# Three edits in one kernel: order of VectorE's work in global attention, loads of value windows in quarters, a tail in 16-bit passes

## The chip, the core and the metric

One core of a Trainium2 chip runs the whole program once. The time is the device time of one execution in microseconds (us); the figure for a kernel is the median of its runs. The kernel before took 5636.32 us.

## What is computed

An image batch `x` of shape (2, 64, 64, 256) goes through four layers:

```
L0  h = x + proj(neighbourhood_attention_7x7(layernorm(x)))        8 heads of 32
    x = h + fc2(gelu(fc1(layernorm(h))))                           hidden 1024, exact gelu
L1  Fourier mixing: 2D real FFT, block-diagonal complex MLP, softshrink, inverse, residual
L2  as L0 with a 3x3 neighbourhood, arsinh norm, hidden 512
L3  group norm, softmax attention over all 4096 tokens of an image (4 heads of 64), projection, residual
```

All arithmetic has to be close to fp32. The kernel gets that from 16-bit matmuls by splitting a tensor into a high part (rounded to 16 bits) and a low part (what the rounding left), and adding high x high, high x low and low x high: three 16-bit passes.

## The kernel before

The program is a chain of phases with a barrier of all engines between two of them: `front_phase` f0 (norm and QKV), `local_attention_phase` l0, `tail_phase` t0, three Fourier phases, f2, l2, t2, statistics, f3, `global_attention_phase` ga, `tail_phase` t3. In a phase each engine has its own instruction list, written out by hand in loops, and semaphores are the only thing that ties them. A wait on one engine holds up everything behind it on that engine. All DMAs named here are issued by SyncE, in the order of its list.

**Local attention** (`local_attention_phase`, L846 on, run as l0 with 7x7 and as l2 with 3x3). Work goes by heads: `n` counts 16 of them (2 images x 8 heads), two heads (u = 0, 1) form a pair, and a head has 32 patches of 8x16 pixels. Per patch TensorE makes scores `sc` (L985, L987), ScalarE the exponential `p32`, TensorE transposes it to `pt` (L993), ScalarE rounds it to `p_hi` (L1044), VectorE takes the low part `p_lo` (L1068), and TensorE multiplies both with the patch's value window (L1009, L1012). Queries and keys of a head come by `load_head` (8 DMAs, L919 and L922) into two buffers. The value windows `vwin[x]` belong to a group of four heads: one small DMA per patch and chunk of the window (L934), 96 per group in l0 (32 patches x 3 chunks), 64 in l2 (2 chunks). TensorE waits for them by quarters of the patches. SyncE stores a finished head (L946), then loads the head after next, then, at certain heads, half of the windows of a later group (48 or 32 DMAs).

**Tail** (`tail_phase`, L1131 on). Sixteen groups of 512 tokens. For each group: transposes of the attention output (`turn_in`), ScalarE copies them to `aT`, `project` multiplies with the projection weights, VectorE adds the residual (`first_stage`) and normalises, `turn_norm` transposes the normalised tile `xn`, then a first layer of eight hidden tiles (`fp`, 16-bit passes, L1356) with gelu on ScalarE (`hT`, L1418), and a second layer in two halves (`op`, fp32, L1308). The next group's input side is woven into this: its transposes follow the hidden tile 0, its projection tile 1, and `turn_norm` stands between the two halves of the second layer. GpSimd adds the biases to the residuals (`res`, `res2`, L1263, 128x1024) and takes the low part of `xT` (L1283).

**Global attention** (`global_attention_phase`, L462 on). 8 heads (over both images) x 8 blocks of 512 queries = 64 blocks; a block has 16 steps `kp` of 256 keys. In a step TensorE makes scores `st` for the step three ahead (L626, L628), two halves of the row maxima for the next block (`mx`, L610) and the value products of this step (L646 to L650). ScalarE makes two exponentials (`p32` and `p_hi`, 128x1024 each), and VectorE and GpSimd share the low parts `p_lo = p32 - p_hi` (VectorE L755, GpSimd L594), 128x512 each; in every fourth step GpSimd does both. They take turns: GpSimd's subtraction of a step waits for VectorE's of the step before, and VectorE's for GpSimd's of the same step. VectorE also reduces both halves of the maxima (L736), turns them to columns after step 7 (L740 to L742), copies the row form to `q_hm` after step 9 (L747), and divides at the end of a block (L773, L776).

Of the kernel before, what the change touches and what calls it, by code (L numbers as in the profile page):

```python
# [20 lines left out]
F16 = mybir.dt.float16  # L21
# [5 lines left out]
P = 128  # L27
# [434 lines left out]
def global_attention_phase(nc, name, qk, v, ident, out, heads, scale):  # L462
# [16 lines left out]
    COL_STEP, ROW_STEP, COPY_STEP = 7, 8, 9  # L479
# [24 lines left out]
    with Phase(nc, name) as ph:  # L504
# [190 lines left out]
        def _(act):  # L695
# [15 lines left out]
            for kp in range(LEAD):  # L711
                whole(0, kp)
                high(kp)
            whole(0, LEAD)
            for j in blocks_of(act):
                for kp in range(LEAD, KP + LEAD):
                    high(kp)
                    whole(j * KP, kp + 1)
# [4 lines left out]
                               ACT.Copy).then_inc(sums_out, 1)  # L723

        @block.vector
        def _(dve):
# [18 lines left out]
            def rows_to_q(mj, u, q0):  # L745
                dve.wait_ge(rows_ready, mj + 1)
                dve.tensor_copy(q_hm[u][hd:P, bass.ds(q0, GT)], row_ps[hd:P, :]).then_inc(q_ready, 1)  # L747

# [9 lines left out]
            def attend(a, j, u, qb, u_next, q_next):  # L758
# [35 lines left out]
            rows_to_q(0, 0, 0)  # L794
# [4 lines left out]
            with dve.Fori(0, HEADS // 2) as a:  # L799
                for u in range(2):  # L800
                    with dve.Fori(0, QB - 1) as qb:
                        attend(a, a * (2 * QB) + u * QB + qb, u, qb, u, (qb + 1) * GT)
                    attend(a, a * (2 * QB) + u * QB + QB - 1, u, QB - 1, 1 - u, 0)
# [42 lines left out]
def local_attention_phase(nc, name, qk, v, ident, masks, out, heads, k, scale):  # L846
# [15 lines left out]
    PARTS = 4  # L862
    TWO = 2
# [6 lines left out]
    with Phase(nc, name) as ph:  # L870
# [20 lines left out]
        consts = ph.sem("consts")  # L891
        head_loaded = ph.sems("head_loaded", 2)
# [16 lines left out]
        CONSTS = 1 + SB + NHG  # L909

        @block.sync
        def _(sp):
# [23 lines left out]

            load_head(0, 0)
            sp.dma_start(idt[:, :], ident).then_inc(consts_in, 16)
            sp.dma_start(mask[:, :, :], masks.rearrange("v p n -> p v n").bitcast(BF16)).then_inc(consts_in, 16)
            sp.wait_ge(consts, CONSTS)  # L940
            load_v(0, 0)
            load_head(1, 1)
            for n in range(B * heads):
# [4 lines left out]

                if n + 2 <= B * heads:
                    load_head(n + 2, u)  # L950

                for half in range(2):
                    last = n - half
                    parts = range(half * PARTS // 2, (half + 1) * PARTS // 2)
                    if last == 0:
                        for x in range(1, NHG):
# [1073 lines left out]
```

## Time and profile before

| | us |
|---|---|
| median of 3 runs | 5636.32 |
| lowest, highest | 5630.84, 5640.19 |
| profiled execution, its own time | 5643.39 |
| its span, first to last instruction | 5641.5 |

In the profile a stage is a stretch of the span: l0 from 240 to 877, t0 from 883 to 1392, l2 from 2137 to 2635, ga's loop from 3329 to 5529. An engine's busy time in a stretch counts its instructions; a matmul's duration reaches over the start of the next one, so durations of single matmuls are longer than their spacing. The granted clock is 1.00 at 2.4 GHz and 0.50 at 1.2 GHz.

### The profile page before, as it was taken

How to read it: one execution, taken by the hardware profiler on the slowest of the kernel's cores; microseconds unless marked ns; L12 is line 12 of the kernel's file. 1: busy time of each engine (PE TensorE's matmuls, PEld its weight loads, DVE VectorE, ACT ScalarE, POOL GpSimd, SP SyncE). 2: the span in 40 equal slices, each digit the busy share in tenths (PEclk: the TensorE clock that was granted, in tenths of full speed). 3: DMA queues.
4: the chain of work that ended last, by engine and by line, in shares of the span. 5: the costliest groups of instructions: out<-in, count | busy, mean ns of one | idle time of the engine just before them, and what ended most of it. 6: DMA issues, size and time to landing. Idle time of an engine off the chain costs nothing. (4 is left out here: it accounts for less than half of the span.)

```text
span 5641.5 us, 143623 instructions
## 1 busy us (share of the span) xinstructions
PE 4714.4 (84%) x48485; PEld 3114.0 (55%) x48485; DVE 3655.5 (65%) x7064; ACT 3772.6 (67%) x5790; POOL 2394.1 (42%) x3014
## 2 busy tenths in 40 slices
PE   6567887998684565787995879999999999999997
PEld 4355665776351343565673536665666666666665
DVE  5567883121211555786443678888888888888883
ACT  5467884442120674787672549998999899989993
POOL 4322222221000342333332736666666666666664
PEclk9788998999677777898996979999999999999999
DMA  4445443111536334554224740101010101010105
GB/s 138 142 105 117 104 87 84 48 55 56 143 64 177 121 119 107 126 118 111 75 74 123 239 102 0 39 0 39 0 39 0 39 0 39 0 39 0 38 0 190
DMA packets 561343, 436.80 MB, mean 77 GB/s; under 512 B 225947, under 2 KB 541469, under 8 KB 548893
## 3 DMA queue, kind: packets, MB, share of 16 engines
q1 hardware_dynamic: 561053, 432.94, 29.8%
q8 instruction: 181, 2.97, 0.2%
q14 instruction: 109, 0.89, 0.1%
HBM read 273.11 MB, written 159.74 MB: 77 GB/s over the span
## 5 line engine op out<-in xcount | busy, mean ns | idle before, releaser
L594 POOL TENSOR_TENSOR ga_p_lo<-ga_p,ga_p_hi 128x512 f16<-128x512 f32 x1281 | 1461.4, 1158 | 804.8 <-DVE ga_p_lo L755 728.1
L736 DVE TENSOR_REDUCE ga_part_max<-ga_mx 128x1 f32<-128x512 f32 x2096 | 1378.0, 686 | 170.5 <-PE ga_mx L610 158.5
L705 ACT ACTIVATE ga_p<-ga_st 128x1024 f32<-128x1024 f32 x1027 | 1051.7, 1024 | 243.5 <-PE ga_st L628 183.6
L708 ACT ACTIVATE ga_p_hi<-ga_st 128x1024 f16<-128x1024 f32 x1026 | 1044.9, 1018 | 0.8 <-issue 0.8
L610 PE MATMUL ga_mx<-ga_k_hh,ga_q_hl 128*128 128x512 f16 x2096 | 808.2, 386 | 72.8 <-DVE ga_part_max L736 44.6
L648 PE MATMUL ga_o_ps<-ga_v,ga_p_hi 128*128 128x64 f16 x8192 | 861.4, 195 | 1.3 <-issue 1.3
L646 PE MATMUL ga_o_ps<-ga_v,ga_p_hi 128*128 128x65 f16 x8192 | 859.1, 193 | 0.0
L650 PE MATMUL ga_o_ps<-ga_v,ga_p_lo 128*128 128x65 f16 x8192 | 856.8, 192 | 0.0
L646 PEld LDWEIGHTS ga_o_ps<-ga_v,ga_p_hi 128*128 128x128 f16 x8192 | 761.3, 96 | 95.0 <-issue 12.3
L626 PE MATMUL ga_st<-ga_q_hl,ga_k_hh 128*128 (+1 forms) x2054 | 781.6, 381 | 12.1 <-issue 11.0
L648 PEld LDWEIGHTS ga_o_ps<-ga_v,ga_p_hi 128*128 128x128 f16 x8192 | 760.4, 97 | 55.5 <-issue 2.9
L628 PE MATMUL ga_st<-ga_q_hm,ga_k_lc 128*128 (+1 forms) x2054 | 781.8, 381 | 2.3 <-issue 2.3
L650 PEld LDWEIGHTS ga_o_ps<-ga_v,ga_p_lo 128*128 128x128 f16 x8192 | 762.1, 99 | 0.0
L1044 ACT ACTIVATE l_ph<-l_pt 110x384 f16<-110x384 f32 (+1 forms) x1024 | 449.8, 439 | 240.2 <-PE l_pt L993 225.7
L755 DVE TENSOR_TENSOR ga_p_lo<-ga_p,ga_p_hi 128x512 f16<-128x512 f32 x769 | 530.7, 690 | 82.2 <-POOL ga_p_lo L594 56.0
L993 PE MATMUL l_pt<-l_ident,l_p 128*110 128x128 f32 (+1 forms) x2560 | 500.5, 296 | 49.5 <-DVE l_pl L1068 21.5
L1103 POOL TENSOR_SCALAR l_bias<-l_neg_max 128x1 f32<-128x1 f32 x1028 | 197.7, 192 | 808.4 <-DVE l_neg_max L1063 795.1
L1068 DVE TENSOR_TENSOR l_pl<-l_pt,l_ph 110x384 f16<-110x384 f32 (+1 forms) x1024 | 498.0, 486 | 65.1 <-ACT l_ph L1044 57.6
L1063 DVE TENSOR_REDUCE l_neg_max<-l_sc 128x1 f32<-128x308 f32 (+1 forms) x1028 | 412.5, 402 | 180.8 <-PE l_sc L987 172.0
L610 PEld LDWEIGHTS ga_mx<-ga_k_hh,ga_q_hl 128*128 (+1 forms) x2096 | 203.2, 97 | 525.5 <-DVE ga_part_max L736 360.4
L1039 ACT ACTIVATE l_p<-l_sc,l_bias 128x308 f32<-128x308 f32 (+1 forms) x1024 | 474.8, 465 | 2.5 <-issue 0.9
L985 PE MATMUL l_sc<-l_k,l_q 128*128 128x308 f16 (+1 forms) x1030 | 295.7, 287 | 158.8 <-DMA l_k<-qk_local 89.4
(194 smaller groups left out, 8363.9 us busy)
## 6 DMA issues: line engine op xcount, KB each, us to landing
l_q<-qk_local SPq DMA_DIRECT2D x136, 256.0 KB, 5.4
l_k<-qk_local SPq DMA_DIRECT2D x136, 256.0 KB, 7.6
qk_local<-f_qks SPq DMA_DIRECT2D x128, 256.0 KB, 2.8
v_local<-f_vs SPq DMA_DIRECT2D x32, 520.0 KB, 3.2
att_local<-l_o SPq DMA_DIRECT2D x32, 512.0 KB, 5.2
t_a<-att_local SPq DMA_DIRECT2D x32, 512.0 KB
x<-t_y SPq DMA_DIRECT2D x128, 128.0 KB
f_x<-x SPq DMA_DIRECT2D x32, 512.0 KB, 4.1
```

What stands on the lines that cost most here:

```text
L594: pool.tensor_tensor(p_lo[kp % RING][:, h, :], p32[kp % RING][:, h, :], p_hi[kp % RING][:, h, :], ALU.subtract).then_inc(low_pool, 1)
L610: pe.matmul(mx[x][:, :], q_hl[u][:, bass.ds(q0 + tq * P, P)], k_hh[u][:, (2 * c + x) * 512:(2 * c + x + 1) * 512], start=True, stop=True). ...
L626: pe.matmul(st[kp % ST][:, h, :], k_hh[u][:, keys], q_hl[u][:, bass.ds(q0, GT)], start=True, stop=False)
L628: last = pe.matmul(st[kp % ST][:, h, :], k_lc[u][:, keys], q_hm[u][:, bass.ds(q0, GT)], start=False, stop=True)
L646: pe.matmul(o, hi, vt[u][:, kt, 0:hd + 1], start=(kt == 0 and tq == 0), stop=done, skip_group_check=True)
L648: pe.matmul(o[:, 0:hd], hi, vt[u][:, kt, hd + 1:vw], start=False, stop=done, skip_group_check=True)
L650: last = pe.matmul(o, lo, vt[u][:, kt, 0:hd + 1], start=False, stop=done, skip_group_check=True)
L705: act.activation(p32[kp % RING][:, :, :], st[kp % ST][:, :, :], ACT.Exp, scale=exp_scale)
L708: act.activation(p_hi[kp % RING][:, :, :], st[kp % ST][:, :, :], ACT.Exp, scale=exp_scale).then_inc(exp_done, 1)
L736: dve.tensor_reduce(part_max[:, k // KC, part:part + 1], mx[x][:, :], AX.X, ALU.max).then_inc(mx_read, 1)
L755: dve.tensor_tensor(p_lo[kp % RING][:, h, :], p32[kp % RING][:, h, :], p_hi[kp % RING][:, h, :], ALU.subtract).then_inc(low_dve, 1)
L993: last = pe.transpose(pt[n % 2][0:ck, ch * P:(ch + 1) * P], p32[n % SB][:, ch * ck:(ch + 1) * ck], idt[:, :])
```

## The change

1. Global attention, VectorE: both maxima of a step are reduced before the step's subtraction. The row copy goes from VectorE (after step 9) to ScalarE (between the two exponentials at step 12).
2. Local attention, SyncE: the windows of a later group are loaded by quarters, one behind each head. At the start SyncE waits only until the windows' edges are zeroed, and the loads of head 1 stand between the two halves of the first group's windows, with one quarter of the second group behind them.
3. The first tail (t0) is built by a new function, `split_tail_phase`. It is `tail_phase` with the projection and the second layer in three 16-bit passes instead of fp32, and what that needs: ScalarE copies the attention input twice (`aT`, `aT_hi`), GpSimd takes `aT_lo`, VectorE splits every hidden tile into `hT_hi` and `hT_lo`, and the weights of both layers are split before the loop. The projection follows hidden tile 3 instead of 1. The other two tails stay as they were.

```diff
@@ global attention @@
-    COL_STEP, ROW_STEP, COPY_STEP = 7, 8, 9
+    COL_STEP, ROW_STEP, COPY_STEP = 7, 8, 12
@@ scalar @@
+            def rows_to_q(mj, u, q0):
+                act.wait_ge(rows_ready, mj + 1)
+                act.activation(q_hm[u][hd:P, bass.ds(q0, GT)], row_ps[hd:P, :], ACT.Copy).then_inc(q_ready, 1)
...
+                    high(kp)
+                    if kp == COPY_STEP:
+                        rows_to_q(j + 1, u_next, q_next)
+                    whole(j * KP, kp + 1)
@@ vector @@
                     n, k = unit_of(kp)
-                    reduce_half((j + n) * UNITS, k, 0)
+                    for x in range(2):
+                        reduce_half((j + n) * UNITS, k, x)
                     if kp + 1 < KP:
                         low(j, kp + 1)
                     else:
                         low(j + 1, 0)
-                    reduce_half((j + n) * UNITS, k, 1)
-                    if kp == COPY_STEP:
-                        rows_to_q(j + 1, u_next, q_next)
@@ local attention, sync @@
+            def load_part(n):
+                group, part = (n + 1) // HG + 1, (n + 1) % HG
+                if group < B * NHG:
+                    load_v(group // NHG, group % NHG, [part])
...
-            sp.wait_ge(consts, CONSTS)
-            load_v(0, 0)
+            sp.wait_ge(v_zeroed, NHG)
+            for part in range(2):
+                load_v(0, 0, [part])
             load_head(1, 1)
+            for part in range(2, PARTS):
+                load_v(0, 0, [part])
+            load_part(-1)
             for n in range(B * heads):
...
-                for half in range(2):
-                    last = n - half
-                    parts = range(half * PARTS // 2, (half + 1) * PARTS // 2)
...
+                load_part(n)
@@ split_tail_phase, tensor @@
+            def project(i, u):
...
+                        for n, (ap, wpart, c) in enumerate((*parts, c) for parts in (HH, HL, LH) for c in range(CH)):
+                            if (half, t, n) == (0, 0, 2 * CH):
+                                pe.wait_ge(at_lo, CH * (g + 1))
...
+            def second(g, half):
+                for c in range(FT):
+                    if half == 0:
+                        pe.wait_ge(h_split, FT * g + c + 1)
+                    for t in range(2):
+                        for n, (hp, wpart) in enumerate((HH, HL, LH)):
...
@@ split_tail_phase, gpsimd, one group @@
+                if more:
+                    residual(i + u, 1 - u)
...
+                        pool.tensor_tensor(xT_lo[:, c, :], xT[:, c, :], xT_hi[:, c, :],
+                                           ALU.subtract).then_inc(xt_lo, 1)
+                if mlp and more:
+                    low_in(2 * i + u + 1)
...
+                    add_bias(res2, y[u], b2s, res2_ready)
@@ split_tail_phase, vector @@
+            def split_hidden(g, m):
+                dve.wait_ge(h_ready, FT * g + m + 1)
+                dve.tensor_scalar(hT_hi[:, m, :], hT[:, m, :], OPERAND_SCALE, None, ALU.mult).then_inc(h_hi, 1)
+                dve.wait_ge(h_hi, FT * g + m + 1)
+                dve.scalar_tensor_tensor(hT_lo[:, m, :], hT[:, m, :], OPERAND_SCALE, hT_hi[:, m, :],
+                                         ALU.mult, ALU.subtract).then_inc(h_split, 1)
...
+                for m in range(PROJECT_AT):
+                    split_hidden(g, m)
+                if more:
+                    first_stage(i + u, 1 - u)
+                for m in range(PROJECT_AT, FT):
+                    split_hidden(g, m)
+                if more:
+                    second_stage(i + u, 1 - u)
```

SyncE's list at the start of l0, around the loads of head 1 (`l_q`, `l_k`), before:

```order
L934 DMA l_v<-v_local 110x1x260 x2
L934 DMA l_v<-v_local 88x1x260
L919 DMA l_q<-qk_local 32x4096 x4
L922 DMA l_k<-qk_local 32x4096 x4
L946 DMA att_local<-l_o 128x32x32
```

and after the change:

```order
L942 DMA l_v<-v_local 110x1x260 x2
L942 DMA l_v<-v_local 88x1x260
L927 DMA l_q<-qk_local 32x4096 x4
L930 DMA l_k<-qk_local 32x4096 x4
L942 DMA l_v<-v_local 110x1x260 x2
```

Before, head 1 stood behind all 96 windows and right ahead of the first store; now 48 windows stand ahead of it and 48, and 24 of the second group, behind it.

VectorE's list in a block of ga, first step and the start of the second (`ga_part_max` are the maxima, `ga_p_lo` the subtraction), before:

```order
L736 TENSOR_REDUCE ga_part_max<-ga_mx 128x1
L752 ISA
L754 ISA
L755 TENSOR_TENSOR ga_p_lo<-ga_p_1,ga_p_hi 128x512
L734 REGISTER_ALU
L736 TENSOR_REDUCE ga_part_max<-ga_mx 128x1
```

and after the change:

```order
L749 TENSOR_REDUCE ga_part_max<-ga_mx 128x1
L747 REGISTER_ALU
L749 TENSOR_REDUCE ga_part_max<-ga_mx 128x1
L761 ISA
L763 ISA
L764 TENSOR_TENSOR ga_p_lo<-ga_p_1,ga_p_hi 128x512
```

The second reduction of a step has moved ahead of its subtraction; the number of instructions between two subtractions is the same.

## Rows read from the trace of the kernel before

**Rows 1.** Busy us (and count) by stage: PE, PEld, DVE, ACT, POOL; clock, DMA share, GB/s.

```profile
240.00:877.00 637.00, 492.87 (x5638) 365.66 (x5638) 496.24 (x1288) 465.26 (x1157) 150.16 (x642) 0.88 0.47 103
2137.00:2635.00 498.00, 369.64 (x4102) 274.03 (x4102) 369.86 (x1288) 369.87 (x1157) 150.22 (x642) 0.87 0.53 114
3329.00:5529.00 2200.00, 2144.08 (x30975) 1345.28 (x30973) 1934.64 (x3200) 2001.55 (x2111) 1460.26 (x1280) 1.00 0.09 18
```

**Rows 2.** SyncE in order of time, l0: start, us, line, DMAs issued.

```profile
254.78 71.45 SPq L934 DMA_DIRECT2D l_v<-v_local  x96
326.27 1.85 SPq L919 DMA_DIRECT2D l_q<-qk_local  x4
...
354.81 37.95 SPq L934 DMA_DIRECT2D l_v<-v_local  x48
...
439.00 5.17 SPq L919 DMA_DIRECT2D l_q<-qk_local  x4
...
813.82 0.40 SPq L946 DMA_DIRECT2D att_local<-l_o  x1
...
876.52 0.40 SPq L946 DMA_DIRECT2D att_local<-l_o  x1
```

**Rows 3.** TensorE in order of time, l0; in brackets idle us before and releaser.

```profile
338.74 0.44 PE L985 MATMUL l_sc<-l_k,l_q 128*128 128x308 f16 x1 [5.93 <-DMA l_k<-qk_local]
454.26 0.44 PE L985 MATMUL l_sc<-l_k,l_q 128*128 128x308 f16 x1 [15.15 <-DMA l_k<-qk_local]
```

**Rows 4.** VectorE in order of time, start of l0.

```profile
245.97 3.52 DVE L1056 MEMSET l_v<- 128x4160 uint32 x1 [0.81 <-issue]
```

**Rows 5.** SyncE and TensorE in order of time, l2.

```profile
2151.64 50.91 SPq L934 DMA_DIRECT2D l_v<-v_local  x64
2214.54 0.33 PE L985 MATMUL l_sc<-l_k,l_q 128*128 128x180 f16 x1 [6.64 <-DMA l_k<-qk_local]
2585.53 0.40 SPq L946 DMA_DIRECT2D att_local<-l_o  x1
...
2634.30 0.40 SPq L946 DMA_DIRECT2D att_local<-l_o  x1
```

**Rows 6.** TensorE in order of time, t0, one group (1037.03 to 1066.40).

```profile
1037.03 0.59 PE L1356 MATMUL t_fp<-t_xT_hi,t_w_hi 128*128 128x512 f16 x2
...
1059.49 7.07 PE L1308 MATMUL t_op<-t_w,t_hT 128*128 128x256 f32 x32
1066.40 0.59 PE L1356 MATMUL t_fp<-t_xT_hi,t_w_hi 128*128 128x512 f16 x2
```

**Rows 7.** TensorE in order of time, f0: eighteen 16-bit matmuls between these starts.

```profile
123.44 0.38 PE L303 MATMUL f_mm<-f_w_hi,f_xT_hi 128*128 128x256 f16 x2
...
125.41 0.59 PE L293 MATMUL f_mm<-f_xT_hi,f_w_hi 128*128 128x512 f16 x2
```

**Rows 8.** Lines L442 and L443, VectorE: ns shortest/median/longest, first and last start.

```profile
L442 DVE CAST f_vs<-f_vlin x96: 428/430/1431, 27.9 to 3263.5; 128x512 f16<-128x512 f32 x96
L443 DVE TENSOR_TENSOR f_vs<-f_vlin,f_vs x96: 691/693/1564, 29.1 to 3264.0; 128x512 f16<-128x512 f32 x96
```

**Rows 9.** GpSimd in order of time, t0, in the group of rows 6.

```profile
1049.03 2.35 POOL L1263 TENSOR_TENSOR t_res<-t_x,t_bp 128x1024 f32<-128x1024 f32 x1 [8.66 <-DMA t_x<-in_x]
```

**Rows 10.** VectorE and GpSimd in order of time, ga, steps 9 to 12.

```profile
4005.22 0.69 DVE L755 TENSOR_TENSOR ga_p_lo<-ga_p,ga_p_hi 128x512 f16<-128x512 f32 x1
...
4009.42 0.69 DVE L755 TENSOR_TENSOR ga_p_lo<-ga_p,ga_p_hi 128x512 f16<-128x512 f32 x1 [0.26 <-POOL ga_p_lo L594]
4010.19 1.16 POOL L594 TENSOR_TENSOR ga_p_lo<-ga_p,ga_p_hi 128x512 f16<-128x512 f32 x1 [0.80 <-DVE ga_p_lo L755]
4011.38 0.69 DVE L755 TENSOR_TENSOR ga_p_lo<-ga_p,ga_p_hi 128x512 f16<-128x512 f32 x1
```

**Rows 11.** TensorE in t2: a row in order of time, and its ten us.

```profile
2753.85 1.09 PE L1297 MATMUL t_tp<-t_ident,t_xn 128*128 128x128 f32 x8 [1.93 <-DVE t_xn L1471]
2750.00:2760.00 10.00, 8.07 (x38) 6.65 (x37) 2.78 (x4) 7.16 (x9) 3.75 (x3) 0.83 0.17 49
```

More of the change, by code:

```diff
@@ L709, in high, with attend @@
                                scale=exp_scale).then_inc(exp_done, 1)
[L711 to L715, printed above, removed]
+            def rows_to_q(mj, u, q0):
+                act.wait_ge(rows_ready, mj + 1)
+                act.activation(q_hm[u][hd:P, bass.ds(q0, GT)], row_ps[hd:P, :], ACT.Copy).then_inc(q_ready, 1)
+            def attend(j, u_next, q_next):
                 for kp in range(LEAD, KP + LEAD):
                     high(kp)
+                    if kp == COPY_STEP:
+                        rows_to_q(j + 1, u_next, q_next)
                     whole(j * KP, kp + 1)
@@ L723, in _ @@
                                ACT.Copy).then_inc(sums_out, 1)
+            rows_to_q(0, 0, 0)
+            for kp in range(LEAD):
+                whole(0, kp)
+                high(kp)
+            whole(0, LEAD)
+            with act.Fori(0, HEADS // 2) as a:
+                for u in range(2):
+                    with act.Fori(0, QB - 1) as qb:
+                        attend(a * (2 * QB) + u * QB + qb, u, (qb + 1) * GT)
+                    attend(a * (2 * QB) + u * QB + QB - 1, 1 - u, 0)
         @block.vector
@@ L743, in max_to_cols @@
                                          ALU.mult, ALU.subtract).then_inc(cols_ready, 1)
-            def rows_to_q(mj, u, q0):
-                dve.wait_ge(rows_ready, mj + 1)
-                dve.tensor_copy(q_hm[u][hd:P, bass.ds(q0, GT)], row_ps[hd:P, :]).then_inc(q_ready, 1)
             def low(j, kp):
@@ L756, in low, with attend @@
                                       ALU.subtract).then_inc(low_dve, 1)
-            def attend(a, j, u, qb, u_next, q_next):
+            def attend(a, j, u, qb):
                 steps = Chain(dve, dve_steps, 2 + OWN * j)
@@ L793, in _ @@
             max_to_cols(0, Chain(dve, dve_steps, 0))
-            rows_to_q(0, 0, 0)
             for k in range(EARLY):
@@ L801, in _ @@
                     with dve.Fori(0, QB - 1) as qb:
-                        attend(a, a * (2 * QB) + u * QB + qb, u, qb, u, (qb + 1) * GT)
-                    attend(a, a * (2 * QB) + u * QB + QB - 1, u, QB - 1, 1 - u, 0)
+                        attend(a, a * (2 * QB) + u * QB + qb, u, qb)
+                    attend(a, a * (2 * QB) + u * QB + QB - 1, u, QB - 1)
 PATCHES = (H // PR) * (W // PC)
@@ L862, in local_attention_phase @@
     PARTS = 4
+    assert PARTS == HG
     TWO = 2
@@ L891, in local_attention_phase @@
         consts = ph.sem("consts")
+        v_zeroed = ph.sem("v_zeroed")
         head_loaded = ph.sems("head_loaded", 2)
@@ L908, in local_attention_phase @@
         PAIRS = HG // 2
-        CONSTS = 1 + SB + NHG
+        CONSTS = 1 + SB
         @block.sync
@@ L950, in _ @@
                     load_head(n + 2, u)
-                for half in range(2):
-                    last = n - half
-                    parts = range(half * PARTS // 2, (half + 1) * PARTS // 2)
-                    if last == 0:
-                        for x in range(1, NHG):
-                            load_v(0, x, parts)
-                    elif last > 0 and (last + 1) % HG == 0 and last + 1 + heads - HG < B * heads:
-                        load_v(last // heads + 1, last % heads // HG, parts)
+                load_part(n)
             for u in range(2):
@@ L1055, in _ @@
             for x in range(NHG):
-                dve.memset(vwin[x][:, NC - 1:PATCHES * NC:NC, :], 0.0).then_inc(consts, 1)
+                dve.memset(vwin[x][:, NC - 1:PATCHES * NC:NC, :], 0.0).then_inc(v_zeroed, 1)
             for x in range(SB):
@@ L1957, in build @@
     local_attention_phase(nc, "l0", qk_l, v_l, ident, a["masks7"], att_l, NHL, 7, HDL ** -0.5)
-    tail_phase(nc, "t0", "layer", att_l, x0, ident, a["w_proj0"], a["b_proj0"], x1, True,
+    split_tail_phase(nc, "t0", "layer", att_l, x0, ident, a["w_proj0"], a["b_proj0"], x1, True,
                a["g20"], a["be20"], a["w10"], a["b10"], a["w20"], a["b20"])
```

365 lines of the change are left out of this document (364 added, 1 removed).

## The prediction

> **What bounds the kernel now.** I first read the busy time of each engine by stage [rows 1]. The reader is to see three different states in it. In both local attention stages TensorE is busy for three quarters of the time at a granted clock of 0.88 and 0.87, no other engine does better, and the DMA engines are half idle: nobody is full, so something waits. In global attention TensorE is busy 2144 of 2200 us. For the local stages I then read SyncE's queue in order of time [rows 2] and TensorE's stretches that a DMA ended [rows 3]. SyncE issues the values' windows as 96 small transfers (0.74 us each), then 48 at a time (0.79 us each), and behind them stand the store of a head and the loads of the head after next. TensorE's 15.15 us at 454.26 is such a load: it was issued at 439.00, because the queue was full of value windows until then. So SyncE's issuing bounds the first twelve heads, and VectorE and ScalarE the last four, where a pair of heads takes 62.7 us (813.82 to 876.52). The first tail is bound by TensorE, which runs its group of 29.37 us without an idle row [rows 6]. Global attention is bound, as I read it, not by TensorE but by the alternation of GpSimd and VectorE over the subtractions [rows 10], below.
>
> **First local stage.** The same 384 transfers are issued, in 24s, one lot behind each head. Per head SyncE then needs 24 x 0.79 = 19.0 us for windows, about 5.2 + 1.8 us for a head's loads [rows 2] and 0.5 us for the store, together 26.5 us, or 53 us per pair against the 62.7 us that the computation takes. The queue no longer sets the pace. Start: SyncE now waits only for the two window memsets, which end at 249.5 [rows 4], not until 254.78: 5.3 us earlier. Head 1 stands ahead of the last 48 windows, which puts them back by 3.7 us, so the last window is issued at 324.7 instead of 326.2. TensorE would have begun head 1 at 338.74 - 5.93 = 332.8 had its load been there [rows 3]; it is there now, so head 1 begins at 331.3, a gain of 7.4 us. The store of head 1 came at 392.8 in this trace (354.81 + 37.95); now head 1 ends near 366. From there seven pairs at 62.7 us: 366 + 439 = 805 instead of 876.5, **71 us less**. The margin: head 2's load is issued at about 343 and landed 15.2 us after issue in the worst row (439.00 to 454.26), at 358; it is wanted at 331.3 + 27.5 = 358.8 (27.5 is half a pair less my estimate of 4 us for the turn from one pair to the next). A miss here costs 1 or 2 us once.
>
> **Second local stage.** The same with two thirds of the windows [rows 5]: 64 took 50.91 us, a pair of heads takes 48.8 us (2585.53 to 2634.30), SyncE needs 2 x (16 x 0.83 + 7.5) = 41.6 us for one (0.80 per window here, raised as in the first stage once loads run beside them). Start: 4.8 us earlier, and head 1 begins 2 us after its windows, near 2207 rather than at 2214.54. The first head's loads come some 2 us late here, since SyncE is free only at 2215. Head 1 ends near 2235, seven pairs more make 2577 instead of 2634: **56 us less**. I take 127 us for both; if a fifth of the stalls stays, it is 100.
>
> **First tail, TensorE's part.** A fp32 half of the second layer takes 6.91 us (1059.49 to 1066.40) [rows 6]; eighteen 16-bit matmuls of 256 columns take 1.97 us, 0.109 each [rows 7]. The new half has 48: 5.25 us. Two halves save 3.3 us; the projection (half as much fp32 work as one half, 3.45 us) becomes 24 matmuls, 2.6 us, and saves 0.8. TensorE alone would do a group in 25.2 us: 4.15 x 15 + 3.3 = 66 us less.
>
> **First tail, VectorE's part.** VectorE gets eight splittings of the hidden tile per group: a conversion like the CAST of the same shape, 0.43 us, and a subtraction like the TENSOR_TENSOR of the same shape, 0.69 us [rows 8], 1.17 us with the gaps. Both rows have maxima of 1.43 and 1.56 us: these are the ones that met a GpSimd instruction and stood until it ended. GpSimd now has 9.4 us of work in a group, two of it the 2.35 us bias additions. I follow the group from its first matmul. Two tiles of the first layer and the transposes between them end at 3.6, the activation and the two copies of the attention input's second piece at 5.6; GpSimd takes its low part (1.16 us, as in [rows 10]) until 6.8 and only then adds the second bias (it did so at 1.0 before) until 9.2. VectorE's third splitting stands until 9.2. Projection sum, statistics: 13.3. GpSimd's other addition starts when the next x has landed, 12.0 after the group's start (1037.03 to 1049.03) [rows 6, 9], and lasts to 14.35, which holds up the fourth splitting. Five splittings at 1.17 end at 20.2; the last 0.65 us of the first half end at 20.9 where TensorE alone would be done at 19.5; normalisation ends at 21.9; turn 0.9 and second half 5.25: 28.05. The group goes from 29.37 to 28.05, so 15 x 1.3 = 20 us, with 3 us more in the last group, less 3.5 to 4.5 us for splitting w2 before the loop can start: **19 us less**, not 66. What is late next is the transpose of the normalised tile, which waits for VectorE.
> A reason for more loss: TensorE now idles about 1 us at that place. In the second tail TensorE idled 1.93 us once before the same transpose [rows 11]; the ten us around it were granted 0.83, between the full 2.4 GHz and the half. The sum so far takes none of this. The Trainium skill (TensorE: Matmul & The Clock Gate, "What's actually happening") says that the slow clock is the default and only activity releases it, which speaks against a change that puts a stall into a stage that had none; by it the stage would fall to 1.2 GHz again and again, while the row shows that 1.9 us of idling cost part of ten us. Taken from the row, each group would lose up to 10 x 0.17 = 1.7 us, 25 us over fifteen groups, and the tail would end 6 us slower than before.
>
> **Global attention.** In the old order VectorE reduces one half, subtracts, reduces the other; now it reduces both, then subtracts. GpSimd's subtraction of a step waits for VectorE's of the step before, and the reverse: 4009.42, 4010.19, 4011.38, a round of 1.96 us, and 4.20 us over the step in which VectorE has none (4005.22 to 4009.42) [rows 10]. Four of these and eight rounds make 32.5 us. A block takes 2200 / 64 = 34.4 us; the other 1.9 us are the column maxima and the division, which VectorE does between two subtractions. In the round VectorE does a subtraction and two reductions in any order: the content between two subtractions is the same, and so is the round. The row copy (about 0.7 us) lay in the 4.2 us gap, which VectorE does not fill: taking it away gives nothing. On ScalarE it is at most the 0.95 us that an instruction there takes on average (2001.55 / 2111), 1 us in 34.4, where ScalarE is busy 91% [rows 1]; it has 3 us free, and the exponentials run more than a step ahead of GpSimd. So **0**. Bounds: TensorE's idle share allows 2200 - 2144 = 56 us less; the other side is the last rival below.
>
> **Sum.** The profiled execution took 5643.4 us (span 5641.5 and 1.9 around it). 5643 - 127 - 19 = 5497. It stood 7 us above the median of the runs, so against the 5636.3 I write 5490, which is 2.6% less. A measurement of this kernel tells about 0.2% from no change.
>
> **The rivals.**
> *The tail reaches TensorE's pace* (66 - 4 us instead of 19): 5448. For it speaks that TensorE was full there; against it the standing of VectorE behind GpSimd [rows 8].
> *The new order in global attention lets TensorE fill up*: 56 us more, 5434, or half, 5462. For it speak TensorE's short waits for the maxima; against it the round of 1.96 us, in which nothing gets shorter.
> *The clock falls in the tail* (25 us): 5515.
> *Quarters free only part*: the loads of a head still come late because windows and heads share the DMA engines (27 us back, 5517, or half of the gain, 5553). The DMA engines are half idle there [rows 1], which speaks against it.
> *The subtraction now waits for the second maximum*, and through it GpSimd and TensorE. The matmul for the second half is issued late in a step, so VectorE may stand where it could have subtracted. There are 12 such subtractions in a block, 768 in all: with 0.1 us each it is 77 us, 5567; from 0.19 us each the whole gain is gone, and at 0.25 the time is 5682, slower. By my reading VectorE reaches the subtraction about 0.1 us before GpSimd lets it, so it should not show.
> *A change that does nothing* would be 5636; with issues moved off a queue on which TensorE waits 15 us at a time I give it no share of its own.
>
> **How the numbers follow.** Forecast 0.47; tail at TensorE's pace 0.14; global attention gains 0.12; clock 0.07; quarters half as good 0.08; waiting for the second maximum 0.12, a quarter of which ends above 5647. The forecast's own range is 5470 to 5515. To hold 8 in 10 I go from 5430 to 5550, which leaves out half of the best case and the upper part of the last one. Faster by over 0.2%: 0.95; within 0.2%: 0.01; slower: 0.04.
>
> **What would show it.** After the change SyncE's queue should have lots of 24 and 16 windows with idle time ahead of each store, no wait of TensorE on a head's load above 3 us, and the first local stage should take 565 us, the second 440. The tail's group should take 28 us with TensorE waiting about 1 us for the normalised tile; 25 us would prove the sum on VectorE wrong. Global attention's 64 blocks should take 34.4 us each, with subtractions of VectorE 1.96 us apart. If they are more than 2.0 apart, the second maximum is what they wait for; if a block takes under 34 us, the alternation was not the bound.

## The result, and the profile after

The changed kernel takes 5578.62 us (median of 4 runs, 5568.41 to 5586.52), the kernel before 5633.58 (4 runs, 5618.97 to 5640.19): a ratio of 0.9905, with a 95% interval of 0.9879 to 0.9931. It is faster by 1.0%, 55 us where 146 were forecast; 5578.62 lies above the range on record. The profiled execution took 5586.5 us (before: 5643.4), so it stands for the whole difference.

I measure the stages from the same DMA issue of SyncE at either end.

| stretch | before, us | after, us | difference | forecast |
|---|---|---|---|---|
| l0, first issue to last store | 636.0 | 581.4 | -54.6 | -71 |
| t0, first load to the first load of the next stage | 509.0 | 478.6 | -30.4 | -19 |
| l2, first issue to last store | 496.4 | 453.7 | -42.7 | -56 |
| from the last front phase's first load to the row of the last three stores | 2566.8 | 2639.1 | +72.3 | 0 |

The remaining 1.5 us lie between these. Busy time in the stages after, which answers to [rows 1] (us; PE, PEld, DVE, ACT, POOL; clock, DMA share, GB/s):

```profile
241.00:823.00 582.00, 484.42 (x5638) 358.05 (x5638) 493.96 (x1288) 463.81 (x1157) 148.96 (x642) 0.91 0.51 113
2053.00:2507.00 454.00, 364.49 (x4102) 267.32 (x4102) 369.13 (x1288) 369.46 (x1157) 148.91 (x642) 0.90 0.59 125
3200.00:5470.00 2270.00, 2169.28 (x30945) 1334.06 (x30944) 1970.19 (x3132) 2033.82 (x2172) 1459.11 (x1279) 1.00 0.08 17
```

The local stages do the same work in less time. Global attention takes longer, and in it TensorE idles 101 of 2270 us, where it idled 56 of 2200. The question is what it waits for. First SyncE's queue in l0 of the changed kernel, which answers to [rows 2] and [rows 3]; behind it three rows of TensorE: the longest and the last of its waits for the windows of head 0, and the longest after them:

```profile
250.26 35.91 SPq L942 DMA_DIRECT2D l_v<-v_local  x48
286.21 1.85 SPq L927 DMA_DIRECT2D l_q<-qk_local  x4
...
289.96 57.19 SPq L942 DMA_DIRECT2D l_v<-v_local  x72
347.19 0.47 SPq L964 DMA_DIRECT2D att_local<-l_o  x1
...
375.41 0.47 SPq L964 DMA_DIRECT2D att_local<-l_o  x1
...
563.31 0.42 SPq L964 DMA_DIRECT2D att_local<-l_o  x1
...
822.65 0.40 SPq L964 DMA_DIRECT2D att_local<-l_o  x1
```

```profile
314.48 0.23 PE L1018 MATMUL l_ov<-l_v,l_ph 110*128 x1 [15.26 <-DMA l_v<-v_local]
332.88 0.23 PE L1018 MATMUL l_ov<-l_v,l_ph 110*128 x1 [9.38 <-DMA l_v<-v_local]
566.55 0.43 PE L994 MATMUL l_sc<-l_k,l_q 128*128 128x308 f16 x1 [4.52 <-issue]
```

No row names a head's load any more: the 15.15 us of [rows 3] are gone, and with them six shorter waits, 49.0 us in all. What is left is the start (44.9 us in four waits for the windows of head 0, before it was 42.8) and one 4.52 us stretch at the turn to the second image, which the kernel before has too:

```profile
608.71 0.44 PE L985 MATMUL l_sc<-l_k,l_q 128*128 128x308 f16 x1 [4.34 <-issue]
```

Global attention: VectorE and GpSimd of the changed kernel at the end of a block, which answers to [rows 10].

```profile
4015.33 0.69 DVE L764 TENSOR_TENSOR ga_p_lo<-ga_p,ga_p_hi 128x512 f16<-128x512 f32 x1 [0.19 <-POOL ga_p_lo L594]
4015.94 0.17 DVE L780 RECIPROCAL ga_rden<-ga_o_sum 128x4 f32<-128x4 f32 x1
4016.36 1.18 DVE L783 TENSOR_TENSOR ga_o<-ga_o_sum,ga_rden 128x256 f32 x1 [0.25 <-DVE ga_rden L780]
4017.46 1.27 DVE L749 TENSOR_REDUCE ga_part_max<-ga_mx 128x1 f32<-128x512 f32 x2
4018.66 0.67 DVE L764 TENSOR_TENSOR ga_p_lo<-ga_p,ga_p_hi 128x512 f16<-128x512 f32 x1
```

```profile
4016.10 1.16 POOL L594 TENSOR_TENSOR ga_p_lo<-ga_p,ga_p_hi 128x512 f16<-128x512 f32 x1 [0.81 <-DVE ga_p_lo L764]
```

The same place in the kernel before, where a maximum stood between the subtraction and the division:

```profile
4017.53 0.69 DVE L755 TENSOR_TENSOR ga_p_lo<-ga_p,ga_p_hi 128x512 f16<-128x512 f32 x1 [0.20 <-POOL ga_p_lo L594]
4018.14 0.68 DVE L736 TENSOR_REDUCE ga_part_max<-ga_mx 128x1 f32<-128x512 f32 x1
4018.74 0.17 DVE L773 RECIPROCAL ga_rden<-ga_o_sum 128x4 f32<-128x4 f32 x1
4019.17 0.57 DVE L776 TENSOR_TENSOR ga_o<-ga_o_sum,ga_rden 128x256 f32 x1 [0.26 <-DVE ga_rden L773]
4019.87 0.69 DVE L736 TENSOR_REDUCE ga_part_max<-ga_mx 128x1 f32<-128x512 f32 x1
4020.48 0.68 DVE L755 TENSOR_TENSOR ga_p_lo<-ga_p,ga_p_hi 128x512 f16<-128x512 f32 x1
```

The subtraction of VectorE releases GpSimd's own, which runs from 4016.10 to 4017.26. The division now comes at once behind the subtraction and ends at 4017.54, just after GpSimd; before it came one maximum later and stood less. The interval between the two subtractions is 3.33 us, before 2.95. Averaged over the loop it is 3.50 against 2.98, and the interval with the column maxima 3.32 against 2.74. The other intervals are what they were, 1.96 and 4.19 us in the median. The two make 64 x 1.09 = 70 of the 72.3 us. All executions of the conversion in the column maxima and of the division, before (L741, L776) and after (L754, L783): ns shortest/median/longest, first and last start.

```profile
L741 DVE TENSOR_SCALAR ga_max_cols<-ga_neg_max x65: 177/412/420, 3311.3 to 5512.7; 128x4 f16<-128x4 f32 x65
L776 DVE TENSOR_TENSOR ga_o<-ga_o_sum,ga_rden x64: 425/659/792, 3364.5 to 5529.6; 128x256 f32 x56, 128x256 f32<-128x256 f32 x8
```

```profile
L754 DVE TENSOR_SCALAR ga_max_cols<-ga_neg_max x65: 176/1140/1145, 3181.7 to 5455.5; 128x4 f16<-128x4 f32 x65
L783 DVE TENSOR_TENSOR ga_o<-ga_o_sum,ga_rden x64: 426/1266/1391, 3235.7 to 5473.1; 128x256 f32 x56, 128x256 f32<-128x256 f32 x8
```

The first tail, a group of the changed kernel (27.3 us, [rows 6] has 29.37), TensorE, VectorE and GpSimd:

```profile
1054.23 1.09 PE L1692 MATMUL t_tp<-t_ident,t_xn 128*128 128x128 f32 x8 [0.67 <-DVE t_xn L1902]
```

```profile
1039.96 2.72 DVE L1859 SCALAR_TENSOR_TENSOR t_hT_lo<-t_hT,t_hT_hi 128x512 f16<-128x512 f32 x1
...
1045.78 1.91 DVE L1857 TENSOR_SCALAR t_hT_hi<-t_hT 128x512 f16<-128x512 f32 x1
```

```profile
1039.60 2.54 POOL L1650 TENSOR_TENSOR t_res<-t_y,t_b 128x1024 f32<-128x1024 f32 x1
1045.05 2.35 POOL L1650 TENSOR_TENSOR t_res<-t_x,t_bp 128x1024 f32<-128x1024 f32 x1 [2.91 <-DMA t_x<-in_x]
```

Two splittings of VectorE stand beside GpSimd's bias additions, and TensorE waits 0.67 us for the normalised tile, where about 1 us was forecast.

### The profile page after: what moved, and what is told of

Its sections match the earlier page's. It is cut to its first block and busy times, and to the rows that moved or that the text cites. A ratio compares the mean times of both kernels' runs of the same rounds, so it can differ in the third digit from the quotient of the medians.

```text
span 5584.7 us, 145469 instructions
## 1 busy us (share of the span) xinstructions
PE 4677.5 (84%) x49125; PEld 3030.6 (54%) x49125; DVE 3887.4 (70%) x7259; ACT 3819.2 (68%) x5887; POOL 2429.7 (44%) x3046
## 5 line engine op out<-in xcount | busy, mean ns | idle before, releaser
L646 PE MATMUL ga_o_ps<-ga_v,ga_p_hi 128*128 128x65 f16 x8192 | 862.4, 193 | 28.5 <-DVE ga_p_lo L764 27.3
L1077 DVE TENSOR_TENSOR l_pl<-l_pt,l_ph 110x384 f16<-110x384 f32 (+1 forms) x1024 | 497.1, 485 | 56.0 <-ACT l_ph L1053 48.8
L1002 PEld LDWEIGHTS l_pt<-l_ident,l_p 128*110 128x110 f32 (+1 forms) x2560 | 275.8, 142 | 237.3 <-ACT l_p L1048 161.0
```

The costliest lines, as they stand in the source:

```text
L646: pe.matmul(o, hi, vt[u][:, kt, 0:hd + 1], start=(kt == 0 and tq == 0), stop=done, skip_group_check=True)
L1002: last = pe.transpose(pt[n % 2][0:ck, ch * P:(ch + 1) * P], p32[n % SB][:, ch * ck:(ch + 1) * ck], idt[:, :])
```

## The experiments

Each was timed in three rounds beside the kernel before. Ratios are to the kernel before of the same runs (5631 to 5636 us), with 95% intervals.

**The order alone, on the kernel before.**

```diff
-                    reduce_half((j + n) * UNITS, k, 0)
+                    for x in range(2):
+                        reduce_half((j + n) * UNITS, k, x)
                     low(...)
-                    reduce_half((j + n) * UNITS, k, 1)
```

> The kernel before with one edit: in every step of global attention VectorE takes both maxima and then subtracts; the row copy stays on VectorE. Local attention and the first tail are those of before. Theory (the small instructions stand behind GpSimd): the conversion of the column maxima and the division now follow directly on a subtraction of VectorE, just when GpSimd starts its own, and stand until that ends. In the changed kernel the two intervals that hold them grew by 0.58 and 0.51 us, so this kernel should be 64 x 1.09 = 70 us slower than before, about 5704, the plain rounds should stay at 1.96 and 4.20 us, and the two instructions should take 1.12 and 1.23 us on average instead of 0.41 and 0.63. Rival (the subtraction waits for the second maximum): also about 70 us slower, but with plain rounds above 2.0 us and the two instructions at their old length. Second rival (the copy on ScalarE costs the time): no change, 5634.

Measured: 5701.65 us, ratio 1.014 (1.0121 to 1.0159). Plain rounds 1.96, gaps 4.20, on average the interval with the column maxima 3.34 and that with the division 3.48 us; in the grouped rows:

```profile
L776 DVE TENSOR_TENSOR ga_o<-ga_o_sum,ga_rden 128x256 f32 x64 | 78.2, 1221 | 12.4 <-DVE ga_rden L773 11.8
L741 DVE TENSOR_SCALAR ga_max_cols<-ga_neg_max 128x4 f16<-128x4 f32 x65 | 73.0, 1124 | 2.2
```

The order alone makes the whole loss. The copy on ScalarE has no part in it, and no subtraction waits for a second maximum.

**The division directly behind the subtraction, the rest as before.**

```diff
                     else:
                         low(j + 1, 0)
+                        divide()
                     reduce_half((j + n) * UNITS, k, 1)
...
-                dve.wait_ge(sums_out, j + 1 + FREE)
-                (reciprocal and division)
```

> The kernel before with one edit: in the last step of a block of global attention, reciprocal and division come directly behind VectorE's subtraction, ahead of the second maximum instead of behind it. The work between two subtractions is the same, only its order differs. Theory (they stand behind GpSimd): the interval goes from 2.99 to about 3.5 us, 64 x 0.51 = 33 us slower, about 5667, and the division takes over 1.1 us instead of 0.63. Rival (only what lies between two subtractions counts, or the waiting for second maxima): no change, 5634.

Measured: 5664.92 us, ratio 1.0066 (1.0049 to 1.0083), 34 us more than before. The interval grew from 2.98 to 3.45 us on average with the same instructions in it, which excludes that only their sum counts. One expectation missed: the division takes 0.89 us on average, not over 1.1, since it starts later (the reciprocal waits 0.22 us for ScalarE's copy of the sums). GpSimd's subtraction lasts here until 4027.91, and the division ends at 4028.19, just behind it, all the same:

```profile
4025.99 0.69 DVE L755 TENSOR_TENSOR ga_p_lo<-ga_p,ga_p_hi 128x512 f16<-128x512 f32 x1 [0.20 <-POOL ga_p_lo L594]
4026.90 0.18 DVE L763 RECIPROCAL ga_rden<-ga_o_sum 128x4 f32<-128x4 f32 x1 [0.22 <-ACT ga_o_sum L722]
4027.34 0.85 DVE L766 TENSOR_TENSOR ga_o<-ga_o_sum,ga_rden 128x256 f32 x1 [0.26 <-DVE ga_rden L763]
...
4029.31 0.67 DVE L755 TENSOR_TENSOR ga_p_lo<-ga_p,ga_p_hi 128x512 f16<-128x512 f32 x1
```

**The old order in two of sixteen steps.**

```diff
+                    early = 1 if kp in (COL_STEP, KP - 1) else 2
-                    for x in range(2):
+                    for x in range(early):
                         reduce_half((j + n) * UNITS, k, x)
                     low(...)
+                    for x in range(early, 2):
+                        reduce_half((j + n) * UNITS, k, x)
```

> The changed kernel with one edit: in the two steps of a block that hold the column maxima and the division (steps 7 and 15 of 16) VectorE takes the order of before, one maximum, subtraction, second maximum; in the other fourteen both maxima come first. Theory (the small instructions stand behind GpSimd): the whole loss of global attention comes back, 72 us less than the changed kernel, about 5507. Rival (the subtraction waits for the second maximum in each of twelve steps): at most two twelfths come back, about 5567. If the copy on ScalarE costs, that part stays: more than 5507 by 64 us for each us that it holds up a block.

Measured: 5582.65 us, ratio 0.9922 (0.9906 to 0.9939): nothing came back, and my expectation failed. The two instructions have their old lengths (0.41 and 0.63 us on average), but the intervals are still 3.32 and 3.57 us. The trace shows why; VectorE around step 7:

```profile
4031.08 0.69 DVE L764 TENSOR_TENSOR ga_p_lo<-ga_p,ga_p_hi 128x512 f16<-128x512 f32 x1 [0.83 <-POOL ga_p_lo L594]
4031.69 0.68 DVE L749 TENSOR_REDUCE ga_part_max<-ga_mx 128x1 f32<-128x512 f32 x1
4032.40 0.19 DVE L753 TENSOR_REDUCE ga_neg_max<-ga_part_max 128x4 f32<-128x32 f32 x1
4032.62 0.42 DVE L754 TENSOR_SCALAR ga_max_cols<-ga_neg_max 128x4 f16<-128x4 f32 x1
4033.07 0.18 DVE L755 SCALAR_TENSOR_TENSOR ga_max_cols<-ga_neg_max,ga_max_cols 128x4 f16<-128x4 f32 x1
4033.19 1.29 DVE L749 TENSOR_REDUCE ga_part_max<-ga_mx 128x1 f32<-128x512 f32 x2
4034.40 0.68 DVE L764 TENSOR_TENSOR ga_p_lo<-ga_p,ga_p_hi 128x512 f16<-128x512 f32 x1
```

A step that ends with a maximum, followed by one that begins with two, has three between its subtractions: 0.6 us of work took the place of 0.7 us of standing. The kernel did not test what it was made for.

**Global attention as before, the other parts changed**, and **the old order in all steps with the copy on ScalarE.**

```diff
-                    for x in range(2):
-                        reduce_half((j + n) * UNITS, k, x)
+                    reduce_half((j + n) * UNITS, k, 0)
                     low(...)
+                    reduce_half((j + n) * UNITS, k, 1)
```

(In the first of the two kernels the row copy is back on VectorE after step 9 as well.)

> The changed kernel with the global attention of before (order and copy); the local stages and the first tail stay changed. By the stages of the two traces the local stages gave 54 and 43 us and the first tail 30: 5634 - 127 = 5507, the same as the kernel in which only steps 7 and 15 have the old order. A difference between the two would be the worth of the copy on ScalarE and of the order in the other fourteen steps: theory 0 within 6 us. Rival (the new parts disturb each other, so that the loss in global attention is not its own): this kernel stays above 5540.

> The changed kernel with the order of before in all sixteen steps (one maximum, subtraction, second maximum); the row copy stays on ScalarE. It differs from the kernel with the whole global attention of before, which took 5511, by the copy alone. Theory: the copy lay in a gap of VectorE and costs ScalarE 0.59 us where it has time: 5511 within 6 us. Rival (ScalarE, busy nine tenths, delays the exponentials): up to 64 x 0.59 = 38 us more, 5549.

Measured: 5511.25 us, ratio 0.9797 (0.978 to 0.9813), and 5503.52 us, ratio 0.9775 (0.9749 to 0.98). The loss comes back either way. Whether the copy on ScalarE gains some us stays open, since the intervals overlap; it costs nothing.

**The column maxima ahead of the subtraction**, in the new order.

```diff
                     for x in range(2):
                         reduce_half((j + n) * UNITS, k, x)
+                    if kp == COL_STEP:
+                        max_to_cols(j + 1, steps)
                     low(...)
-                    if kp == COL_STEP:
-                        max_to_cols(j + 1, steps)
```

> The changed kernel with one edit: in step 7 of a block the three instructions of the column maxima come ahead of VectorE's subtraction instead of behind it. Both maxima still come first in every step. What lay wrong in the last trial is avoided: there the return to the order of before put a third maximum between two subtractions (the intervals with the column maxima and the division stayed at 3.31 and 3.58 us although both instructions had their old lengths). Theory (what counts is how much VectorE does between two subtractions, and a small instruction stands if it comes while GpSimd subtracts): when the two maxima are over, 1.28 us behind the subtraction, GpSimd's 1.16 us are over too, so the conversion takes under 0.3 us instead of 1.12, the interval is 1.96 + 0.5 = about 2.45 us instead of 3.32, and the kernel gains 64 x 0.87 = 56 us, about 5523. Rival (waiting for the second maximum in every step): no gain, 5579.

Measured: 5520.70 us, ratio 0.9798 (0.9775 to 0.9822). The conversion takes 0.17 us in place of 1.14:

```profile
4005.69 0.17 DVE L754 TENSOR_SCALAR ga_max_cols<-ga_neg_max 128x4 f16<-128x4 f32 x1
4005.90 0.18 DVE L755 SCALAR_TENSOR_TENSOR ga_max_cols<-ga_neg_max,ga_max_cols 128x4 f16<-128x4 f32 x1
```

The size came out (58 us against 56), the place not quite: it is the interval of 4.20 us ahead of step 8 that holds the column maxima now and is 4.65 long (on average from 4.22 to 4.74), while the one of 3.32 is back at 1.96. These two make 64 x 0.83 = 53 of the 58 us.

**GpSimd's double steps moved**, so that both small groups lie in a long interval.

```diff
-        return (1,) if kp % 4 != 3 else ()
+        return (1,) if kp % 4 != 1 else ()
```

(and the same in the function for GpSimd.)

> The changed kernel with one edit in global attention: the steps in which GpSimd does both halves of the low part are 1, 5, 9 and 13 of a block, not 3, 7, 11 and 15. The division (behind step 15) and the column maxima (behind step 7) then lie in an interval of 4.20 us, in which VectorE has four maxima and one subtraction, 3.3 us, and 0.9 us free. Theory (the block is the sum of these intervals, and those with small instructions are longer than 1.96): 1.36 + 1.54 us less per block if the small instructions fit, then TensorE's 2144 us in 2200 become the bound: about 56 us under the block of before, near 5450. If a small instruction stands until all three subtractions of GpSimd are done (3.4 us), two intervals grow from 4.20 to about 6.5 us and the gain is 0.6 x 64 less, or none: 5540 to 5580. Rival (waiting for the second maximum): no change, 5579.

Measured: 5527.15 us, ratio 0.9814 (0.9788 to 0.9841). 51 us came back, where the expectation had about 5450, or 5540 to 5580 in its worse case; neither came out. The intervals with the division and the column maxima are 4.72 and 5.46 us on average. The plain rounds are 2.03 us in the median here and 2.02 on average, in the changed kernel 1.96 and 1.97; at eight of them a block that takes some 20 us, and what makes them longer no run shows. At the column maxima, VectorE beside three subtractions of GpSimd in a row (4215.99 to 4219.38):

```profile
4215.83 0.18 DVE L753 TENSOR_REDUCE ga_neg_max<-ga_part_max 128x4 f32<-128x32 f32 x1
4216.04 1.14 DVE L754 TENSOR_SCALAR ga_max_cols<-ga_neg_max 128x4 f16<-128x4 f32 x1
4217.22 1.07 DVE L755 SCALAR_TENSOR_TENSOR ga_max_cols<-ga_neg_max,ga_max_cols 128x4 f16<-128x4 f32 x1
```

Each of two instructions stands through one subtraction of GpSimd; none stood through all three (3.39 us).

**Division one step later as well.**

```diff
                     for x in range(2):
                         reduce_half((j + n) * UNITS, k, x)
+                    if kp == 0:
+                        divide(j, steps, *last)
+                    if kp == COL_STEP:
+                        max_to_cols(j + 1, steps)
                     low(...)
...
-                (column maxima behind the subtraction of step 7; reciprocal and division behind step 15)
```

> The changed kernel with the small instructions moved in VectorE's order of global attention: both maxima first in every step, the column maxima ahead of the subtraction of step 7, and reciprocal and division in step 0 of the next block, behind its two maxima and ahead of its subtraction. Theory (small instructions cost only their own length once GpSimd's subtraction is over): the column maxima cost 0.45 us more than a plain round, as in the kernel with them ahead, and the division 0.17 + 0.16 + 0.28 = 0.6 to 0.75 us instead of 1.5; against the kernel with the column maxima ahead (5521) that is 64 x 0.8 = 51 us less, about 5470. If TensorE's own pace of 2.03 us per step holds instead, the block cannot fall under 32.6 us and the kernel not under 5460. Rival (the division also gains by coming late because ScalarE's copy is ready only then, and now waits elsewhere): above 5500.

Measured: 5482.82 us, ratio 0.973 (0.9711 to 0.9748). The division takes 0.43 us, its interval 2.82 us on average instead of 3.47: 64 x 0.65 = 42 us, of which 38 show against the kernel with the column maxima ahead. I had expected 51, from 0.8 a block.

**The second bias first, and both bias additions moved, in the first tail.**

```diff
-                if more:
-                    residual(i + u, 1 - u)
                 (low part of the normalised input)
+                if more:
+                    residual(i + u, 1 - u)
-                if mlp and more:
-                    low_in(2 * i + u + 1)
                 (addition of the second bias)
+                if mlp and more:
+                    low_in(2 * i + u + 1)
```

(The first of the two kernels has only the lower half of this edit.)

> The changed kernel with one edit in the first tail: GpSimd adds the second bias ahead of the low part of the attention input of the next group, not behind it. In the trace of the changed kernel this addition runs from 1039.60 to 1042.14 and a subtraction of VectorE stands 2.72 us beside it; GpSimd is idle from 1058.95 to 1063.63, when VectorE has little to do. The addition can start when the last sum of the group before is done, near 1061.3, and ends at 1063.8, 0.2 us after the low part would have started. Theory (TensorE's wait of 0.67 us and VectorE's standing follow from that addition): VectorE gains 2.0 us per group, TensorE's waits for the normalised tile and for the hidden tile's low parts go, up to 1.3 us of 27.36, less 0.2 for the late low part: 15 x 1.1 = 16 us less, about 5563. Rival (VectorE's work alone makes it late): no change, 5579. Rival (the low part of the attention input is late, and with it the projection): up to 15 x 2.5 = 38 us more.

> The changed kernel with both bias additions of GpSimd in the first tail moved: first the low part of the normalised input, then the addition for x, then that of the second bias, then the low part of the next attention input. In the kernel that moved the second bias alone, a conversion of VectorE stood 2.58 us beside the addition for x, and TensorE still waited 0.68 and 0.23 us in a group of 26.87 us. Theory (these are what is left of GpSimd's hold on VectorE): the group falls to about 26.1 us, and the kernel is 0.75 x 15 = 11 us under that one, about 5555. Rival (the addition for x then pushes the low part behind it, and the projection waits): 5566 or more.

Measured: 5566.43 us, ratio 0.9877 (0.9852 to 0.9903), with a group of 26.87 us; and 5544.15 us, ratio 0.9848 (0.9829 to 0.9867), with one of 25.36. In the second TensorE has no idle row in the middle groups of the tail, and 25.36 is nearly the 25.2 us that the prediction gave for TensorE alone; I had expected 26.1. VectorE still stands beside GpSimd, but 0.8 to 1.0 us at a time and where nobody waits for it:

```profile
1010.82 1.40 DVE L1857 TENSOR_SCALAR t_hT_hi<-t_hT 128x512 f16<-128x512 f32 x1 [1.32 <-ACT t_hT L1828]
1012.26 1.53 DVE L1859 SCALAR_TENSOR_TENSOR t_hT_lo<-t_hT,t_hT_hi 128x512 f16<-128x512 f32 x1
```

**Local attention alone, on the kernel before.** The diff is the two hunks of the change in that function.

> The kernel before with one part of the change: local attention as changed (windows in quarters behind each head, head 1 ahead of the last windows, SyncE waits for the window memsets alone). Global attention and the first tail are those of before. Theory (the parts do not touch each other): the two stages give the 54 and 43 us that the trace of the changed kernel shows, 97 us less than before, about 5537. Rival (part of that came from the first tail or global attention starting at another moment): another sum. My term on record was 127 us, 5507.

Measured: 5535.55 us, ratio 0.9835 (0.9818 to 0.9851): 96 us less, the sum of the stages' 97. The parts add up.

**All of it: both bias additions and the small instructions at their new places.**

> Both of the last two edits together: the small instructions of global attention at their new places and both bias additions moved. Theory (the stages follow each other with a barrier between, so gains add): 5470 - 24 = about 5446. Rival (they share something): less than the sum of the two gains.

Measured: 5449.60 us, ratio 0.9675 (0.9656 to 0.9693): the best of all, 2.3% under the changed kernel (0.9675 / 0.9905). The two edits alone gave 96 and 34 us, together 129: they add.

## Why the prediction was wrong

**Global attention: the failed step.** It is 72 of the 89 us by which the change of the profiled execution (57) missed the 146. The forecast put this stage at nothing. The other terms make the rest: the local stages 16 and 13 us too much, the first tail 11 too little, 1.5 between the stages. "In the round VectorE does a subtraction and two reductions in any order: the content between two subtractions is the same, and so is the round." For the plain rounds this held to about 0.01 us (1.96 and 4.19 in the median). It fails for the two rounds of a block whose content includes instructions that stand beside GpSimd. Moving a maximum from behind the subtraction to ahead of it left them directly behind the release of GpSimd, and they stood its whole subtraction. I had read the mechanism off [rows 8] and used it for the tail, yet put the column maxima and the division down as "the other 1.9 us", a constant. In the kernel before they already took 0.41 and 0.66 us where their shortest was 0.18 and 0.43, which says that they stood there too. The order-only kernel shows the size, the two kernels with the small instructions elsewhere the cause.

The Trainium skill (SBUF — State Buffer, "Who interferes with whom") says that a conversion in a two-port mode and an operation with two inputs in SBUF block against a GpSimd instruction, that whichever starts first holds the ports for its whole length, and that a reduction does not contend. All of it agrees with these rows: 1.14 us for the conversion and 1.27 for the division, 0.18 for the reduction ahead of it. Read together with the order of the instructions it would have given the sign.

**The rival that named the right size was wrong.** "The subtraction now waits for the second maximum" gave 5567, 12 us from the result, by 0.1 us in each of 768 subtractions. No plain round grew (1.96 us in the median before, after and in the order-only kernel), so it did not happen. A time that fits is no evidence for its mechanism.

**First local stage, 16 us too much.** The mechanism held: SyncE's queue was the bound, and every wait on a head's load went. Two sizes were off. Head 1 was stored at 375.41, 134.2 us into the stage and not 125.5. The last window of its group came at 332.88 and its first scores at 336.03, 94.8 us into the stage, 4 us later than I had it; 2.4 of these are the windows (the 72 beside running loads took 0.79 us each, the 96 of [rows 2] had taken 0.74). From there to its last output it took 37 us, not the 35 of the forecast; why is open, but the granted clock was 0.64 in the first four of them. And the store stood 2 us more behind the windows:

```profile
336.03 0.42 PE L994 MATMUL l_sc<-l_k,l_q 128*128 128x308 f16 x1
```

```profile
372.85 0.40 POOL L1121 TENSOR_TENSOR l_o<-l_o_sum,l_rden 128x128 f32<-128x128 f32 x1 [1.72 <-DVE l_o_sum L1087]
```

The other 8 us are "seven pairs at 62.7": pairs take 62.8 where nothing happens, but 69.6 and 64.9 around the turn to the second image. The row of that turn stood in the trace before; I had no term for it.

**Second local stage, 13 us too much.** The same: head 1 was 2.6 us late, the turn cost 8 us (56.3 and 50.5 us for two pairs instead of 49.5 each), and undisturbed pairs took 49.4 instead of 48.8. These make 15; the end that the prediction worked out, 2577 against 2634, is 57 us less and not the 56 it went on with.

**First tail, 11 us too little.** From the first layer's first matmul of one group to that of the next there are fifteen intervals. They gained 30.4 us where 20 were forecast: the thirteen in the middle take 27.55 us each (28.05 forecast, 29.37 before), the first gained 3.1 us and the last 3.6. The start and the end went nearly as forecast: that first matmul comes 36.1 us into the stage instead of 33.2, a loss of 2.8 us where 3.5 to 4.5 stood for splitting w2, and behind the last group's first matmul 2.9 us are gained, 3 forecast. So the step that was mis-sized is the sum along VectorE and GpSimd in a group; which of its terms, no run separates. That VectorE's standing beside the bias additions, and not TensorE, sets the pace is shown by the kernel with both moved, which reached TensorE's pace, at 25.36 us. The changed kernel shows it too: its last interval, in which GpSimd adds a bias once and not twice, takes 25.79 us. The clock rival fell: between the first and the fourteenth store of the tail the granted clock was 1.00, though TensorE idled 18 of 358 us. Nor did the stage fall to 1.2 GHz again and again, as the prediction had concluded for a stage with such a wait.

```profile
895.95:1254.10 358.15, 340.17 (x2393) 231.19 (x2392) 240.32 (x429) 168.74 (x247) 123.11 (x78) 1.00 0.19 57
```

**The rest** held as far as the runs resolve it: with the copy on ScalarE instead of VectorE the two kernels in the old order have overlapping intervals.

## What to carry to other kernels

When two engines take turns on a shared resource, an instruction's price depends on which side of the hand-over it stands: put the small ones where the other engine is idle, ahead of the release and not behind it. A row whose median is well above its shortest (412 and 177 ns here) may already be standing beside another engine, and a change in order changes that. A forecast "the content is the same" needs a look at each kind of round, not at the commonest.

## What the runs showed of the hardware

- A VectorE conversion of 128x4 elements took 0.17 us with GpSimd idle and 1.14 us behind GpSimd's start; a division of 128x256 took 0.43 and 1.27. Reductions and the reciprocal next to them kept their 0.17 to 0.19 us.
- Between GpSimd instructions that follow one another without a pause (3.39 us for three), a standing VectorE instruction gets its turn: it stood through one, 1.14 and then 1.07 us.
- TensorE's granted clock stayed 1.00 with waits of 0.67 us in each group of the tail and with five of 1.0 to 1.6 us in global attention. It did not where TensorE idled longer: at a turn from one pair of heads to the next in global attention it waited 3.42 us, and the six us from just before the end of that wait were granted 0.50.

```profile
3766.76 0.60 PE L626 MATMUL ga_st<-ga_q_hl,ga_k_hh 128*128 x1 [3.42 <-issue]
```

```profile
3766.00:3772.00 6.00, 5.24 (x34) 2.76 (x35) 1.98 (x3) 1.94 (x2) 1.09 (x1) 0.50 0.92 199
```
